# Two adjacency tiles held in the mask buffer's idle half, and value rows padded to 72 words

### What does this kernel compute?

```python
def _L0_gnn_ref(X, A, W, b, a_self, a_neigh):
    feats = jnp.einsum('bnf,hfu->bhnu', X, W)
    e_self = jnp.einsum('bhnu,hu->bhn', feats, a_self)
    e_neigh = jnp.einsum('bhnu,hu->bhn', feats, a_neigh)
    dense = e_self[..., :, None] + e_neigh[..., None, :]
    dense = jax.nn.leaky_relu(dense, negative_slope=0.2)
    dense = dense + NEG_BIG * (1.0 - A[:, None, :, :])
    att = jax.nn.softmax(dense, axis=-1)
    out = jnp.einsum('bhij,bhju->bhiu', att, feats) + b[None, :, None, :]
    ...
    return jax.nn.relu(out)

def _L1_gnn_ref(x, adj, W):
    deg = jnp.sum(adj, axis=-1, keepdims=True)
    agg = jnp.einsum('bij,bjf->bif', adj, x) / jnp.maximum(deg, EPS)
    out = jnp.einsum('bnf,of->bno', jnp.concatenate([x, agg], axis=2), W)
    return jax.nn.relu(out)

x = _layernorm(x + _L0_gnn_ref(x, adj, ...), axis=-1)
x = _layernorm(x + _L1_gnn_ref(x, adj, ...), axis=-1)
```

### What does the change do?

Adjacency tiles 6 and 7 no longer share the three slots: they have places of their own in mask slots 4 to 7, and are loaded once the last head's sums are done. The row sums on ScalarE come in another order and at other output tiles. Each value row of 65 words takes 72 words (288 bytes) in the first two parts and 72 bf16 (144 bytes) in the third; matmuls still read 65. A one-element sigmoid follows the exponentials.

```diff
--- before.py
+++ after.py
@@ -61,6 +61,10 @@
     ADJ_BANKS = (3, 7)
     ADJ_SLOTS = 3
 
+    STAGED = 6
+    DEG_ORDER = (0, 1, 2, 6, 7, 3, 4, 5)
+    DEG_AT = {0: (0,), 1: (1,), 2: (2,), 4: (6,), 5: (7,), 6: (3, 4)}
+
 
     XT_BANKS = (6, 7, 6, 7, 0, 1, 0, 1)
     FT_BANKS = (0, 1, 4, 5, 4, 5, 4, 5)
@@ -95,11 +99,13 @@
 
         pool32 = x1_parts[:, :, :, :].rearrange("p k t d -> p (k t d)").bitcast(F32)
 
-        HEAD = 2 * T * U1
+
+        ROW = 72
+        HEAD = 2 * T * ROW
         HALF_HEAD = T * U1
 
         def head_of(words):
-            return words.rearrange("p (k t u) -> p k t u", k=2, t=T)
+            return words.rearrange("p (k t u) -> p k t u", k=2, t=T)[:, :, :, 0:U1]
 
         val32 = [head_of(pool32[:, 0:HEAD]), head_of(pool32[:, T * D - HEAD:T * D])]
 
@@ -109,7 +115,6 @@
         trl = sb("trl", [P, KC, HALF * P], F32R)
         adj_nat = sb("adj_nat", [P, ADJ_SLOTS, N], F32)
         lead_x = adj_nat[:, 0:2].rearrange("p s (k d) -> p (s k) d", k=2)
-        adj_halves = [adj_nat[:, s].bitcast(BF16).rearrange("p (n z) -> p n z", z=2)[:, :, 1] for s in range(ADJ_SLOTS)]
         adj_t = sb("adj_t", [P, T, N], U16)
         row_copy = sb("row_copy", [P, N], BF16)
 
@@ -127,7 +132,7 @@
         tail_x = step[:, :, :].rearrange("p s n -> p (s n)").bitcast(F32).rearrange("p (t d) -> p t d", t=HALF)
         mask = sb("mask", [P, MASK_SLOTS, N], U16)
         rest32 = [head_of(sb(f"rest32_{i}", [P, HEAD], F32)[:]) for i in range(2)]
-        third = sb("third", [P, 2, 2, T, U1], BF16)
+        third = sb("third", [P, 2, 2, T, ROW], BF16)[:, :, :, :, 0:U1]
 
         def upper_half(words):
             return words.bitcast(BF16).rearrange("p k t (u z) -> p k t u z", z=2)[:, :, :, :, 1]
@@ -155,12 +160,21 @@
         sd1 = sb("sd1", [P, 2], F32)
         rs1 = sb("rs1", [P, 2], F32)
         degc = sb("degc", [P, T], F32)
+        warm = sb("warm", [P, 1], F32)
         deg_sum = sb("deg_sum", [P, T], F32)
         eps = sb("eps", [P, 2], F32)
         nb = sb("nb", [P, T], F32)
         rdeg = sb("rdeg", [P, T], F32)
 
         mask32 = mask[:, :, :].rearrange("p s n -> p (s n)").bitcast(F32)
+        adj_staged = mask32[:, 4 * D:8 * D].rearrange("p (s n) -> p s n", s=T - STAGED)
+
+        def adj_rows_at(t):
+            return adj_nat[:, t % ADJ_SLOTS] if t < STAGED else adj_staged[:, t - STAGED]
+
+        def adj_halves(t):
+            return adj_rows_at(t).bitcast(BF16).rearrange("p (n z) -> p n z", z=2)[:, :, 1]
+
         o2s = mask32[:, 0:2 * D].rearrange("p (s d) -> p s d", s=2)
         y_out = mask32[:, 2 * D:4 * D].rearrange("p (s d) -> p s d", s=2)
 
@@ -185,7 +199,13 @@
         x_in = [Signal(sem(f"x_in{t}"), 16) for t in range(T)]
         lead_in = [Signal(sem(f"lead_in{t}"), 16) for t in range(HALF)]
         tail_in = [Signal(sem(f"tail_in{t}"), 16) for t in range(HALF)]
-        a_in = [Signal(sem(f"a_in{s}"), 16 * len(range(s, T, ADJ_SLOTS))) for s in range(ADJ_SLOTS)]
+        a_in = [Signal(sem(f"a_in{s}"), 16 * STAGED // ADJ_SLOTS) for s in range(ADJ_SLOTS)]
+        staged_in = [Signal(sem(f"staged_in{t}"), 16) for t in range(T - STAGED)]
+
+        def adj_landed(engine, b, t):
+            landed = a_in[t % ADJ_SLOTS] if t < STAGED else staged_in[t - STAGED]
+            engine.wait_ge(landed.sem, landed.at(b, 16 * (t // ADJ_SLOTS + 1) if t < STAGED else 16))
+
         y_stored = [sem(f"y_stored{s}") for s in range(2)]
 
         def signal(name, per_batch):
@@ -293,12 +313,12 @@
                 sp.dma_start(tail_x[:, t - HALF, :], x[b, t * P:(t + 1) * P, :]).then_inc(tail_in[t - HALF].sem, 16)
 
             def load_adj(b, t):
-                s = t % ADJ_SLOTS
-                sp.dma_start(adj_nat[:, s, :], adj[b, t * P:(t + 1) * P, :]).then_inc(a_in[s].sem, 16)
+                landed = a_in[t % ADJ_SLOTS] if t < STAGED else staged_in[t - STAGED]
+                sp.dma_start(adj_rows_at(t), adj[b, t * P:(t + 1) * P, :]).then_inc(landed.sem, 16)
 
             def load_late_adj(b, t):
                 sp.wait_ge(at_ps.sem, at_ps.at(b, t - ADJ_SLOTS + 1))
-                sp.wait_ge(deg_row.sem, deg_row.at(b, t - ADJ_SLOTS + 1))
+                sp.wait_ge(deg_row.sem, deg_row.at(b, DEG_ORDER.index(t - ADJ_SLOTS) + 1))
                 load_adj(b, t)
 
             def store_y(b, t):
@@ -325,6 +345,8 @@
             load_adj(0, 2)
             for t in range(HALF, T):
                 load_tail(0, t)
+            for t in range(STAGED, T):
+                load_adj(0, t)
             sp.wait_ge(w1_ps, 2 * KC)
             for t in range(T):
                 load_x(0, t)
@@ -332,16 +354,19 @@
                 sp.wait_ge(xt_ps.sem, xt_ps.at(0, 2 * s + 2))
                 load_adj(0, s)
             store_scores(0, 0)
-            for t in range(3, T):
+            for t in range(3, STAGED):
                 load_late_adj(0, t)
             with sp.Fori(0, B - 1) as b:
                 first_scores(b)
                 for s in range(2):
-                    sp.wait_ge(at_ps.sem, at_ps.at(b, T - 1 + s))
+                    sp.wait_ge(at_ps.sem, at_ps.at(b, STAGED - 2 + s))
+                    stand(sp)
                     sp.wait_ge(deg_row.sem, deg_row.at(b, T - 1 + s))
                     stand(sp)
                     load_lead(b + 1, 2 * s)
                     load_lead(b + 1, 2 * s + 1)
+                sp.wait_ge(at_ps.sem, at_ps.at(b, STAGED))
+                stand(sp)
                 load_adj(b + 1, 2)
                 for h in range(2, H):
                     load_scores(b, h)
@@ -354,9 +379,13 @@
                 stand(sp)
                 for t in range(HALF, T):
                     load_tail(b + 1, t)
+                sp.wait_ge(sums_ps.sem, sums_ps.at(b, H * GROUPS))
+                stand(sp)
+                for t in range(STAGED, T):
+                    load_adj(b + 1, t)
                 store_scores(b + 1, 0)
                 for t in range(T):
-                    for late in {4: (3, 4), 5: (5, 6), 6: (7,)}.get(t, ()):
+                    for late in {4: (3, 4), 5: (5,)}.get(t, ()):
                         load_late_adj(b + 1, late)
                     sp.wait_ge(res_ok.sem, res_ok.at(b, t + 1))
                     load_x(b + 1, t)
@@ -425,11 +454,11 @@
                      bank[XT_BANKS[t]][:].rearrange("p (k n) -> p k n", k=KC)).then_inc(xt_hi.sem, 1)
 
             def degrees(b, t):
-                landed = a_in[t % ADJ_SLOTS]
-                act.wait_ge(landed.sem, landed.at(b, 16 * (t // ADJ_SLOTS + 1)))
-                if t >= 1:
-                    act.wait_ge(deg_row.sem, deg_row.at(b, t))
-                act.activation(row_copy[:], adj_nat[:, t % ADJ_SLOTS], ACT.Copy,
+                done = DEG_ORDER.index(t)
+                adj_landed(act, b, t)
+                if done:
+                    act.wait_ge(deg_row.sem, deg_row.at(b, done))
+                act.activation(row_copy[:], adj_rows_at(t), ACT.Copy,
                                accum_out=deg_sum[:, t:t + 1]).then_inc(deg_row.sem, 1)
 
             def score_rows(b, i):
@@ -458,6 +487,7 @@
                 weight_exp(key_w[:, 0], dn, 1.0)
                 weight_exp(key_w[:, 1], dn, SLOPE)
                 weight_exp(qry_exp[:], ts_hi, SLOPE - 1.0)
+                act.activation(warm[:], eps[:, 0:1], ACT.Sigmoid)
                 for g in range(H * T):
                     make_step(g)
                     if more and g - 9 in TURN_AT:
@@ -517,6 +547,7 @@
                         act.wait_ge(o2_ps.sem, o2_ps.at(b, t))
                         x_high(b + 1, t - 1)
                     if more and t == T - 1:
+                        degrees(b + 1, 5)
                         act.wait_ge(o2_ps.sem, o2_ps.at(b, T))
                         x_high(b + 1, T - 1)
                     by_degree(t)
@@ -526,15 +557,12 @@
                         x1t_high(t + 2)
                     if t >= 1:
                         ln1_root(t - 1)
-                    if more and HALF <= t < T - 1:
-                        if t == HALF:
-                            act.wait_ge(deg_row.sem, deg_row.at(b, T))
-                        degrees(b + 1, 2 * (t - HALF))
-                        degrees(b + 1, 2 * (t - HALF) + 1)
+                    if more and t == 0:
+                        act.wait_ge(rdeg_ok.sem, rdeg_ok.at(b, 1))
+                        act.wait_ge(deg_row.sem, deg_row.at(b, T))
+                    for row in DEG_AT.get(t, ()) if more else ():
+                        degrees(b + 1, row)
                 ln1_root(T - 1)
-                if more:
-                    degrees(b + 1, T - 2)
-                    degrees(b + 1, T - 1)
 
             for t in range(HALF):
                 x_high(0, t)
@@ -542,7 +570,7 @@
             act.wait_ge(ft_ps.sem, ft_ps.at(0, HALF))
             for t in range(HALF, T):
                 x_high(0, t)
-            for t in range(T):
+            for t in DEG_ORDER:
                 degrees(0, t)
```

(5 more changed lines are left out.)

### What does the profiler show before the change?

The page is one execution under the profiler, slowest core; times in us unless marked ns, Lnnn a source line. Parts: engine busy times, 40 slices in busy tenths (PEclk is TensorE's granted clock), DMA queues, the critical chain, the costliest instruction groups (busy, mean ns, idle before and its releaser), DMA issues.

```text
span 3537.1 us, 135243 instructions
## 1 busy us (share of the span) xinstructions
PE 3394.3 (96%) x58432; PEld 2886.4 (82%) x58432; DVE 2461.7 (70%) x4364; ACT 1872.3 (53%) x2441; POOL 285.1 (8%) x252
## 2 busy tenths in 40 slices
PE   5999999999999999999999999999999999999998
PEld 4978879787796877968789697896978879788795
DVE  4857668576685766858678585785857758576685
ACT  3736546364464645636456363563736537365463
POOL 0020200202001020010201002010020200202001
PEclk9999999999999999999999999999999999999999
DMA  4113031130311303122031220312203131130310
GB/s 170 52 31 128 27 115 57 36 114 23 115 58 46 107 21 118 54 64 89 23 124 45 75 84 20 127 39 83 77 25 128 33 108 52 31 128 27 96 34 24
DMA packets 98396, 248.37 MB, mean 70 GB/s; under 512 B 14720, under 2 KB 14720, under 8 KB 97792
## 3 DMA queue, kind: packets, MB, share of 16 engines
q1 hardware_dynamic: 97792, 239.38, 20.6%
HBM read 205.26 MB, written 34.08 MB: 68 GB/s over the span
## 4 chain that ended last, share of the span: by engine, by line
PE 82%; DVE 9%; issue 5%; DMA 2%; ACT 2%; SPq 0%; DVEq 0%; ACTq 0%; POOL 0%; POOLq 0%
PE six L859 69%; PE pair L859 9%; DVE xs L738 2%; DVE stats L743 2%; PE six L996 2%; DVE feat L630 1%; DMA out_dram<-mask 1%; PE pair L888 1%; PE six L888 1%; DVE rs L751 0%; PE pair L897 0%; ACT x_parts L472 0%; DVE trl L619 0%; PE six L897 0%; DVE nb L753 0%
## 5 line engine op out<-in xcount | busy, mean ns | idle before, releaser
L859 PE MATMUL six<-rest,mask 128*128 128x65 bf16 x16384 | 1554.6, 194 | 3.1 <-issue 2.6
L859 PE MATMUL six<-x_parts,mask 128*128 128x65 bf16 x16384 | 1554.1, 193 | 2.2 <-issue 0.8
L859 PE MATMUL six<-third,mask 128*128 128x65 bf16 x16384 | 1554.1, 193 | 0.2
L859 PEld LDWEIGHTS six<-x_parts,mask 128*128 128x128 fp8e4 x16384 | 1538.2, 97 | 9.7 <-issue 8.0
L859 PEld LDWEIGHTS six<-rest,mask 128*128 128x128 fp8e4 x16384 | 1534.3, 97 | 6.8 <-issue 4.6
L859 PEld LDWEIGHTS six<-third,mask 128*128 128x128 fp8e4 x16384 | 1537.7, 97 | 0.0
L450 ACT ACTIVATE step<-s_bc,n_step 128x1024 uint16<-128x1024 f32 x1024 | 1092.1, 1138 | 369.7 <-DVE mask L688 369.0
L688 DVE TENSOR_TENSOR mask<-adj_t,step 128x1024 uint16<-128x1024 uint16 x1024 | 651.3, 685 | 24.7 <-ACT step L450 24.7
L859 PE MATMUL six<-adj_t,x_parts 128*128 128x512 fp8e4 x1536 | 387.3, 379 | 8.8 <-ACT x_parts L472 6.4
L393 POOL TENSOR_TENSOR s_bc<-feat,rden 128x512 f32<-128x512 f32 x112 | 124.1, 1113 | 3009.6 <-DVE s_bc L731 2980.8
L859 PEld LDWEIGHTS six<-adj_t,x_parts 128*128 128x128 f16 x1536 | 146.1, 98 | 186.4 <-issue 24.9
(11 more groups left out here) (117 smaller groups left out, 4952.0 us busy)
## 6 DMA issues: line engine op xcount, KB each, us to landing
adj_nat<-in_adj_dram SPq DMA_DIRECT2D x128, 512.0 KB, 4.5
s_bc<-self_scores SPq DMA_DIRECT2D x128, 512.0 KB, 3.8
xs<-in_x_dram SPq DMA_DIRECT2D x128, 256.0 KB, 4.1
out_dram<-mask SPq DMA_DIRECT2D x128, 256.0 KB, 3.9
adj_nat<-in_x_dram SPq DMA_DIRECT2D x64, 256.0 KB, 5.2
step<-in_x_dram SPq DMA_DIRECT2D x64, 256.0 KB, 3.7
xs<-in_L_gnn_W_dram SPq DMA_DIRECT2D x1, 2048.0 KB, 11.7
feat<-in_L_gnn_W_dram SPq DMA_DIRECT2D x4, 256.0 KB, 3.6
```

What stands on the lines that cost most here:

```text
L859: return pe.matmul(o, l, r, start=start, stop=stop, skip_group_check=True)
```

### How long did it take before?

| | before |
|---|---|
| time, median of 3 (lowest, highest) | 3538.81 us (3531.39, 3540.57) |
| profiled execution: its time / its span | 3539.05 / 3537.1 us |
| TensorE matmul busy | 3394.3 us (96%) |
| TensorE weight load busy | 2886.4 us (82%) |
| VectorE / ScalarE / GpSimd busy | 2461.7 / 1872.3 / 285.1 us |
| mean granted TensorE clock | 0.986 |
| TensorE waiting for adjacency loads, in total | 6.2 us |
| TensorE waiting for the drain of adjacency rows | 12.3 us, 15 times |
| TensorE idle ahead of the first matmul of a batch (released by "issue") | 59.6 us, 14 times |

### What was expected?

TensorE was taken to bound the kernel, busy 3394.3 of 3537.1 us. From 3538.8 us, 6 at batch ends and 3 in the prologue came off, about 3530, shaded to 3528 us for alignment; range 3470 to 3543.

### Did it help?

The kernel needs nearly the same time, 0.22% less.

The kernel after takes 3529.58 us (median of 16 runs, 3523.14 to 3535.52) and the kernel before 3535.53 us (16 runs, 3530.94 to 3543.29). The ratio is 0.9978, with a 95% interval of 0.9970 to 0.9986: 0.22% faster, about 8 us (the medians lie 6 us apart).

The account below looks back on a forecast made before the run.

Parts of the forecast that it names:

- TensorE waits for the last sum anyway.: End of a batch: after VectorE's sum ends at 1593.20, 4.38 us pass before the next batch's first matmul.
- Only some 0.1 to 0.8 us per batch; 0.4 us times 15 is 6 us.: End of a batch: staging two tiles early removes TensorE's 1.06 us drain wait, but saves only 6 us in all.
- About 3 us in the prologue.: Prologue: two tiles loaded ahead take perhaps 3 us off TensorE's 6.2 us of waits for adjacency loads.
- No clear cost of alignment.: Head loop: misaligned value rows cost at most about 70 us in all, with 0 taken as likeliest.
- the line through wider matmuls: Head loop: 128 columns at 56 ns and 512 at 215 ns give 30 ns for 65, against 31.3 ns taken.
- a small gain of alignment: Head loop: the forecast was shaded from about 3530 to 3528 us for it.
- The forecast of a slower kernel: Early output tiles: degree sums on ScalarE delay copies by 1 us in three tiles per batch, giving about 3575 us.
- The chances: Whole kernel: faster by over 0.3% 0.50, within 0.3% 0.40, slower 0.10.

### Why was the prediction right, and where it was not?

**The main cause.** The gain comes with the staging. With the two tiles staged, the row sums in their new order and the sigmoid, but value rows of 65 words, the kernel was 0.16% faster (ratio 0.9984, 0.9975 to 0.9993); with the padding alone nothing was gained (1.0005, 0.9996 to 1.0014). The staging brings the last adjacency transposes of each batch forward by 1.1 us. But the next batch starts only 0.25 us earlier on average, since at the turn of the loop that start comes some 4 us after VectorE's last sum, which moved by 0.07 us. Over the 14 turns that is 3.5 us; at the 15th end, where the loop is left, the last batch starts 3.15 us after the last product's last matmul in both kernels. The prologue gives 2 to 3 us more: of the eight kernels profiled (before, after and six variants), the three without staging reach the first batch's first matmul at 72.3 to 74.8 us and the five with it at 69.4 to 71.7 us. Together some 5 to 6 us, beside some 8 measured (4.9 to 10.6 by the interval).

**"TensorE waits for the last sum anyway."** Right that TensorE's own last work does not decide, and shown by runs. Doing the last transposes twice, 0.9 us more of TensorE work in each batch, left the kernel after at 3525.8 us (ratio 0.9974). Swapping two copies on ScalarE, so that the sum ends 0.56 us earlier, brought the next batch's start forward by 0.48 us and the kernel to a ratio of 0.9938. The swap also moved VectorE's drain of the x tile turned for the next batch, which ends 0.6 us behind the sum, so that it is the sum and not this drain is argued from the order of the waits in the code. The runs went further than the prediction: even in the kernel before the transposes hardly mattered, as doubling them there cost 3 us (ratio 1.0009) and not 13. One reading was off: after the sum's end at 1593.20 us not 4.38 but 4.54 us pass to the next batch's first matmul; 4.38 us is TensorE's own idle time.

**"Only some 0.1 to 0.8 us per batch; 0.4 us times 15 is 6 us."** 0.25 us measured, 3.5 us in 14 turns. VectorE's last sum itself explains 0.07; the other 0.18 is a shorter distance from sum to first matmul, 4.20 to 4.02 us. That average varies between the eight profiles from 4.02 to 4.25 us, and is 4.05 with the padding alone, so not all of it need be the staging's: the average time from the last product to the next batch is 6.57 to 6.71 us in the three profiles without staging and 6.42 to 6.54 in the four that have it and leave ScalarE's copies in their order, 0.17 us between the means.

**"About 3 us in the prologue."** 1.7 us between the two profiles, 2.6 us between the means of the profiles with and without staging.

**"No clear cost of alignment."** Right for the time. The bound beside it, 1.4 ns per matmul from the line through wider matmuls, was given to alignment where it belongs to something else. This is the weak step: an excess of unknown cause was named a bound for alignment, and it put a chance on a gain that the padding did not bring. With all three matmuls of a value reading the compact part the pitch fell by 0.9 ns to 30.4, which is nearly the line's 30 ns; that run also read the same columns three times over, and the two were not parted. What it took away is the long distance behind the second part, 33.1 ns in the kernel after; behind the first part, whose columns are every other bf16 of a row just the same, it is 30.1 ns there. The Trainium skill, "SBUF — State Buffer", section "Door 1: The DMA port swizzle (why `[64,N]` ≈ `[32,N]`)", has a note that SBUF is read in lines of 16 bytes, at full rate as long as two or more accesses fall into one line. Four of the halves fall into each, so by it their stride would be free. The 30.1 ns behind the first part agree with that; the cause of the 33.1 ns behind the second is open. The further 2 us that were taken off for "a small gain of alignment" have no run behind them. The padding put the rows of the first two parts 288 bytes apart, a multiple of 32, and those of the third 144 bytes, a multiple of 16 only; wider rows there were not tried.

**The forecast of a slower kernel**, row sums among the output tiles holding up ScalarE's copies by 1 us in three tiles, did not happen: from the last matmul of the neighbours' aggregation to the last product 42.27 us pass per batch in both kernels. The 1.1 us that the stretch up to TensorE's last work got shorter (44.46 to 43.35 us) lie all behind that product.

**The chances.** The prediction put 0.50 on faster by over 0.3%, though it took no cost of alignment as likeliest; 0.22% was measured. Key tile 0, whose rows in the first two parts were aligned before as well, had been looked at in stretches of 1.5 us, too coarse to tell. Start by start it does stand out in the kernel before, 30.8 ns against 31.2 to 31.6 for the other tiles. But with every row padded it went to 31.8 ns and the others only to 31.1 to 31.5, so aligned rows as such were not what made it fast.

**Luck.** The forecast of 3528 us lies 2 us from the 3529.6 measured, but it starts from 3538.8 us, a median of three runs, where sixteen give 3535.5. The forecast gain was 11 us and the measured one 8 by the ratio, or 6 between the medians, so a part of the nearness is chance.

### What carries over to other kernels?

Before crediting the removal of a wait near the end of a loop turn, find what the next turn's first instruction really follows. Here that was a copy and a sum behind the last product: reordering two copies, which ends the sum 0.56 us earlier, brought the next batch forward by 0.48 us, and 1.1 us less ahead of the busiest engine's last work only by 0.25. A cost found as an excess over a line through other shapes is not yet the cost of the property one means to change: test that property alone, here stride and alignment apart.

### What did the runs show of the hardware?

From the last sum of a batch to the next batch's first matmul 4.0 to 4.3 us pass on average at the 14 turns of the loop in every kernel here, with no release that the profile shows. At the 15th end the loop is left and the last batch's code follows. There it is 0.74 us in all eight profiles, and the first matmul waits for VectorE's drain of the turned x tile. The timeline of the kernel after, at that end:

```profile
3319.73 0.69 DVE L825 TENSOR_TENSOR s_bc<-pair,mask 128x512 f32<-128x512 f32 x1 [1.96 <-ACT mask L444]
3320.34 0.68 DVE L647 TENSOR_TENSOR trl<-six,trh 128x512 fp32r<-128x512 f32 x1
...
3321.17 0.47 PE L887 MATMUL pair<-trh,wah_wide 128*128 128x512 f32 x1 [1.85 <-DVE trl L647]
```

So some 3.3 us of the 4 belong to the loop's turn. The DMA packets of the traces show what lies in them. At each of the 112 turns of the eight profiles a packet of 16 KiB on an instruction queue starts 1.0 to 1.9 us after the sum's end (median 1.3) and takes 0.9 to 2.1 us; the first matmul comes 1.6 to 2.3 us after it has landed (median 1.7). At the 15th ends no such packet starts between the sum's end and the first matmul. Landing later makes the start later: 2.52 us after the sum's end on average in the kernel before, 2.31 in the kernel after, whose distances from sum to first matmul are 4.20 and 4.02 us. Whose code the packet brings is not recorded. The Trainium skill, "Runtime: NRT & Kernel Launch", section "Instruction fetch mechanics", says that a taken branch out of the current window makes the sequencer fetch its target before it goes on. The packets and the short 15th end agree with that, and no run here changed the branch.

The pause is followed by slow matmuls. Windows of the kernel after behind two turns of the loop: us from:to, length, busy (matmuls), granted clock, DMA share, GB/s:

```profile
1588.57:1590.57 2.00, 2.00 (x5) 0.50 0.52 190
1590.57:1592.57 2.00, 2.00 (x7) 0.50 0.24 90
1592.57:1594.57 2.00, 2.00 (x6) 0.52 0.14 50
1594.57:1596.57 2.00, 2.00 (x10) 1.00 0.04 8
...
1801.50:1806.50 5.00, 0.04 (x1) 0.96 0.39 114
1806.50:1808.50 2.00, 2.00 (x5) 0.50 0.35 129
1808.50:1810.50 2.00, 2.00 (x8) 0.74 0.35 135
1810.50:1812.50 2.00, 2.00 (x10) 1.00 0.05 11
```

After 4 to 5 us with hardly a matmul the granted clock is 0.50, that is 1.2 GHz, and it is back at 2.4 GHz 2.8 to 6.2 us after the batch's first matmul. The stretch from that matmul to the transposes of the score rows takes 7.0 to 8.6 us, with no steady relation to the length of the pause (3.7 to 5.2 us of idle TensorE on average). It goes with the clock: it is 7.0 to 7.8 us at the 49 turns where the full clock is back within 4.5 us, and 8.1 to 8.6 us at the 55 where that takes over 5 us. Of the 14 turns 4 are of the short kind in the profile of the kernel before, 7 in that of the kernel after and 10 in that with the two copies swapped, which moves a whole execution by several microseconds. The head loop varies too: its mean per batch lies between 98.4 and 99.1 us in the kernels that read all three parts, in no order of padding or staging, by pauses of 0.1 to 1.4 us, most of them at the same few places.

The padding changed which matmuls are slow without changing their mean. With starts more than 80 ns apart left out, the start that follows a matmul on the second part comes after 32.0 ns before and 33.1 ns after, and the other two distances fell from 31.2 and 30.8 ns to 30.1 and 30.6. Key tile 0 went from 30.8 to 31.8 ns. Why is open.
